# The feed-forward loop of a two-layer kernel: a new order of work on every engine, and three PSUM banks for each up product instead of two

### Which function is being tuned?

```python
def rmsnorm(x):
    return x * jax.lax.rsqrt(jnp.mean(x * x, axis=-1, keepdims=True) + 1e-06)
def activation_quant(x):
    scale = 127.0 / jnp.clip(jnp.max(jnp.abs(x), axis=-1, keepdims=True), EPS, None)
    return jnp.clip(jnp.round(x * scale), -128, 127) / scale
def bitlinear(x, w):
    xn = rmsnorm(x)
    return jnp.einsum('bsi,oi->bso', activation_quant(xn), weight_quant(w))   # weights: -1, 0, 1 times a scale
h = jax.nn.silu(bitlinear(x, w1)) * bitlinear(x, w2)        # D_FF = 2048
return bitlinear(h, w3)
...
x = x + jnp.tanh(g_xattn[0]) * _L0_xattn_ref(_layernorm(x, axis=-1), ctx_2048, ctx_2048, ...)
x = x + jnp.tanh(g_ffn[0]) * _L0_ffn_ref(_layernorm(x, axis=-1), L0_ffn_w1, L0_ffn_w2, L0_ffn_w3)
x = x + jnp.tanh(g_xattn[1]) * _L1_xattn_ref(...)
x = x + jnp.tanh(g_ffn[1]) * _L1_ffn_ref(...)
```

### What does the change do?

The loop is written as one list of calls per engine (`row_block`), with the same arithmetic. The tail of a row block (last product, square, sums, scale, rounding, cast) moves into the next call, between the first steps of the next block: VectorE's `h_scale` comes after two products, ScalarE's silu of a slice comes ahead of the square of the slice before it, and the plane tanh comes ahead of the last silu. The statistics of x are made three blocks ahead and the scale two blocks ahead. Each up product has three PSUM banks by turns instead of two (six in all, where four were used), and the small per-row values and `xc` have two or four homes. VectorE takes the largest value of h over two slices at once, so in two instructions per block instead of four. GpSimd makes `xc` with one instruction instead of two and `he` with one instead of two, for which VectorE makes one more small value, `s_sq`; GpSimd's empty semaphore steps (`fence`) fall away. SyncE starts the transpose of a block one iteration later in its list and stores a row block one iteration later. The hardware loops on ScalarE and GpSimd are written out. What `+` lines replace and the code above shows is left out below.

```diff
-        psA, psB, psO, psX = core.bank[0:4:2], core.bank[1:4:2], core.bank[6], core.bank[7]
+        NUP = 3
+        psA, psB, psO, psX = core.bank[0:3], core.bank[3:6], core.bank[6], core.bank[7]
...
+            def row_block(n):
+                if n >= 1:
+                    h_turn(n - 1, (n - 1) % 2)
+                if n == 2:
+                    sp.wait_ge(s["bias_made"], 1)
+                    sp.dma_start(core.gb_d.rearrange("(p c) -> p c", c=EC), br[:]).then_inc(s["bias_out"], 16)
+                if n >= 2:
+                    turn_n(n - 2)
                 if n + 2 < NT:
                     sp.wait_ge(s["plane_sub"], n + 1)
                     load_planes(n + 2, n % 2)
-                if 2 <= n < NKV + 4:
-                    stage_weights(n - 2)
+                if 3 <= n < NKV + 5:
+                    stage_weights(n - 3)
...
             def statistics(n):
+                st.start(n)
+                if n >= 1:
+                    dve.wait_ge(s["mv"], n)
+                st.link(dve.bn_stats(stats[:], x_tile(n)))
+                dve.bn_aggr(mv[:, n % 2, :], stats[:]).then_inc(s["mv"], 1)
+            def scale(n):
...
                 dve.wait_ge(s["y"], n)
-                dve.tensor_scalar(cq[:], rm[:], r2[:], QMAX, ALU.mult, ALU.mult).then_inc(s["cq"], 1)
+                dve.tensor_scalar(cq[:], rm[:], r2[:, n % 2:n % 2 + 1], QMAX, ALU.mult, ALU.mult).then_inc(s["cq"], 1)
+                q = n % 4
+                dve.tensor_scalar(sa[:, q:q + 1], m[:], w_scale[:, 0:1], None, ALU.mult)
+                ch.link(dve.tensor_scalar(sbb[:, q:q + 1], m[:], w_scale[:, 1:2], None, ALU.mult))
+                dve.tensor_scalar(s_sq[:, q:q + 1], sbb[:, q:q + 1], sbb[:, q:q + 1], 1.0 / FF, ALU.mult, ALU.mult).then_inc(s["sab"], 1)
                 assert ch.n == NCH, ch.n
...
-            def product(n, p, k):
-
-                dve.wait_ge(s["sil"], NSL * n + k + 1)
-                dve.wait_ge(s["b_mm"], NSL * n + k + 1)
-                dve.tensor_tensor(h[:, p, k * SL:(k + 1) * SL], sil[:, k % 2, :], psB[k % 2][:], ALU.mult).then_inc(s["h"], 1)
-                dve.wait_ge(s["h"], NSL * n + k + 1)
-                dve.tensor_reduce(hmax[:, p, k:k + 1], h[:, p, k * SL:(k + 1) * SL], AX.X, ALU.max,
+            def product(n, k):
+
+                p, i = n % 2, NSL * n + k
+                dve.wait_ge(s["sil"], i + 1)
+                dve.wait_ge(s["b_mm"], i + 1)
+                dve.tensor_tensor(h[:, p, k * SL:(k + 1) * SL], sil[:, k % 2, :], psB[i % NUP][:], ALU.mult).then_inc(s["h"], 1)
+
+            def h_maximum(n, half):
+
+                p = n % 2
+                dve.wait_ge(s["h"], NSL * n + 2 * half + 2)
+                dve.tensor_reduce(hmax[:, p, half:half + 1], h[:, p, 2 * half * SL:2 * (half + 1) * SL], AX.X, ALU.max,
                                   apply_absolute_value=True).then_inc(s["hmax"], 1)
...
+            def row_block(n):
+                p = n % 2
+                if n >= 1:
+                    product(n - 1, 3)
+                    h_maximum(n - 1, 1)
+                    h_sums(n - 1, 1 - p)
+                if n < NT:
+                    product(n, 0)
+                    if n + 3 < NT:
+                        statistics(n + 3)
+                    product(n, 1)
+                if n >= 1:
+                    h_scale(n - 1, 1 - p)
+                if n < NT:
+                    h_maximum(n, 0)
+                    product(n, 2)
+                    if n + 2 < NT:
+                        scale(n + 2)
+                if n >= 1:
+                    h_cast(n - 1, 1 - p)
+                if n >= 2:
+                    residual(n - 2, p)
...
             statistics(0)
+            statistics(1)
             last_spread()
             scale(0)
-            dequantise(0, 0)
-            statistics(1)
+            statistics(2)
...
-                pc.link(pool.tensor_scalar(veps[:], mv[:, 1:2], LN_EPS, None, ALU.add))
-                fence(pool, s["pool_fence"])
-                pc.link(pool.tensor_tensor(rstd[:], veps[:], core.neg_half[:, 0:1], ALU.pow))
-                pc.link(pool.tensor_tensor(xc[:], x_tile(n), mv[:, 0:1].to_broadcast([P, E]), ALU.subtract))
-                pool.tensor_tensor(xc[:], xc[:], rstd[:].to_broadcast([P, E]), ALU.mult).then_inc(s["xc"], 1)
+                pc.link(pool.tensor_scalar(veps[:], mv[:, p, 1:2], LN_EPS, None, ALU.add))
+                pc.link(pool.tensor_tensor(rstd[:, p:p + 1], veps[:], core.neg_half[:, 0:1], ALU.pow))
+                if n >= 2:
+                    pool.wait_ge(s["y"], n - 1)
+                pool.tensor_scalar(xc[:, p, :], x_tile(n), mv[:, p, 0:1], rstd[:, p:p + 1], ALU.subtract, ALU.mult).then_inc(s["xc"], 1)
...
-                hc.link(pool.tensor_scalar(hv[:], hs[:], b, b, ALU.mult, ALU.mult))
-                hc.link(pool.tensor_scalar(he[:], hv[:], 1.0 / FF, RMS_EPS, ALU.mult, ALU.add))
+                hc.link(pool.tensor_scalar(he[:], hs[:], s_sq[:, q:q + 1], RMS_EPS, ALU.mult, ALU.add))
                 hc.link(pool.tensor_tensor(r3[:], he[:], core.neg_half[:, 0:1], ALU.pow))
...
+            def row_block(n):
+                if n >= 1:
+                    h_norm(n - 1)
+                if n + 3 < NT:
+                    norm(n + 3)
+                if n < NT:
+                    sum_planes(n, n % 2)
+                if n == 1:
+                    bias_steps()
...
+            def silu(n, k):
+                i, q = NSL * n + k, n % 4
+                act.wait_ge(s["a_mm"], i + 1)
                 if k == 0:
                     act.wait_ge(s["sab"], n + 1)
-                wait_count(act, s["h"], NSL * n + k - 1)
-                act.activation(sil[:, k % 2, :], psA[k % 2][:], ACT.Silu, scale=sa[:, p:p + 1]).then_inc(s["sil"], 1)
+                wait_count(act, s["h"], i - 1)
+                wait_count(act, s["sq"], i - 1)
+                act.activation(sil[:, k % 2, :], psA[i % NUP][:], ACT.Silu, scale=sa[:, q:q + 1]).then_inc(s["sil"], 1)
...
+            def row_block(n):
+                if n >= 1:
+                    square(n - 1, 3)
+                if n < NT:
+                    silu(n, 0)
+                    silu(n, 1)
+                    square(n, 0)
+                    if n + 1 < NT:
+                        x_evac(n + 1, (n + 1) % 2)
+                    square(n, 1)
+                    silu(n, 2)
+                if n >= 1:
                     for q in range(NSL):
+                        h_round(n - 1, (n - 1) % 2, q)
+                if n == 1:
+                    act.wait_ge(s["bias_clip"], 1)
+                    act.activation(ba[:], br[:], ACT.Abs).then_inc(s["bias_sign"], 1)
+                    act.activation(bs[:], br[:], ACT.Sign).then_inc(s["bias_sign"], 1)
+                if n < NT:
+                    square(n, 2)
+                    if n + 2 < NT:
+                        y_round(n + 2)
+                    plane_tanh(n)
+                    silu(n, 3)
...
+                i = NSL * n + k
-                wait_count(pe, s["sil"], NSL * n + k - 1)
+                wait_count(pe, s["sil"], i - NUP + 1)
-                    mm = pe.matmul(psA[k % 2][:], xqT[:, p, c, :], w_up(0, k)[:, c, :], start=(c == 0), stop=(c == EC - 1))
+                    mm = pe.matmul(psA[i % NUP][:], xqT[:, p, c, :], w_up(0, k)[:, c, :], start=(c == 0), stop=(c == EC - 1))
-                wait_count(pe, s["h"], NSL * n + k - 1)
+                wait_count(pe, s["h"], i - NUP + 1)
-                    mm = pe.matmul(psB[k % 2][:], xqT[:, p, c, :], w_up(1, k)[:, c, :], start=(c == 0), stop=(c == EC - 1))
+                    mm = pe.matmul(psB[i % NUP][:], xqT[:, p, c, :], w_up(1, k)[:, c, :], start=(c == 0), stop=(c == EC - 1))
```

More of the change, by code:

```diff
@@ L1071, in phase2 @@
         br, ba, bs = (sb(n, [P, EC]) for n in ("b_br", "b_ba", "b_bs"))
[L1073 to L1077, removed]
+        stats, mv = sb("f_stats", [P, 6]), sb("f_mv", [P, 2, 2])
+        veps, amax, ms, ms_eps, m, rm, cq = (sb("f_" + n, [P, 1]) for n in ("veps", "amax", "ms", "ms_eps", "m", "rm", "cq"))
+        rstd, r2 = sb("f_rstd", [P, 2]), sb("f_r2", [P, 2])
+        sa, sbb, s_sq = sb("f_sa", [P, 4]), sb("f_sb", [P, 4]), sb("f_s_sq", [P, 4])
+        xc, y = sb("f_xc", [P, 2, E]), sb("f_y", [P, E])
         xqT = sb("f_xqT", [P, 2, EC, P], BF16)
@@ L1082, in phase2 @@
         hT = sb("f_hT", [P, 2, FC, P], BF16)
-        hmax, hss = sb("f_hmax", [P, 2, NSL]), sb("f_hss", [P, 2, NSL])
-        hm, hs, hv, he, r3, rb, m3, rm3, c3 = (
-            sb("f_" + n, [P, 1]) for n in ("hm", "hs", "hv", "he", "r3", "rb", "m3", "rm3", "c3"))
+        hmax, hss = sb("f_hmax", [P, 2, 2]), sb("f_hss", [P, 2, NSL])
+        hm, hs, he, r3, rb, m3, rm3, c3 = (
+            sb("f_" + n, [P, 1]) for n in ("hm", "hs", "he", "r3", "rb", "m3", "rm3", "c3"))
         out_s = sb("f_out_s", [P, 2])
@@ L1091, in phase2 @@
         wsum = sb("plane_sum", [P, EC * E])
```

(153 more changed lines are left out.)

### Where does the old version spend its time?

How to read it: one execution, slowest core, us unless ns; L and a number is a source line. 1 busy time by engine, 2 the same in 40 slices (tenths; PEclk the granted TensorE clock), 3 DMA queues, 4 the chain that set the end, 5 groups by cost and what they waited for, 6 DMA issues and landing times. The chain is left out here.

```text
span 1362.5 us, 22354 instructions
## 1 busy us (share of the span) xinstructions
PE 1204.3 (88%) x7097; PEld 936.8 (69%) x7114; DVE 924.1 (68%) x1834; ACT 757.9 (56%) x1768; POOL 627.7 (46%) x636
## 2 busy tenths in 40 slices
PE   3999999999577778747899999999999999999688
PEld 3788888888233333315678888888888888888466
DVE  6678888883667777637667666666666666675375
ACT  3787777763466676636545454554555545455221
POOL 4225888885566666513233333333333333333143
PEclk8999999999789999989999999999999999999989
DMA  6464445432835644430300101010010101000143
GB/s 208 150 227 140 143 160 178 147 110 70 186 70 152 176 128 91 103 103 36 109 24 17 55 8 54 23 54 23 15 47 15 54 23 54 23 16 8 39 132 123
DMA packets 112711, 119.10 MB, mean 87 GB/s; under 512 B 67073, under 2 KB 71169, under 8 KB 112385
## 3 DMA queue, kind: packets, MB, share of 16 engines
q1 hardware_dynamic: 112640, 118.21, 28.7%
HBM read 75.20 MB, written 28.31 MB: 76 GB/s over the span
## 5 line engine op out<-in xcount | busy, mean ns | idle before, releaser
L1876 ACT ACTIVATE pr<-bank,s_nbias,q_scale 128x256 f32<-128x256 f32 x256 | 141.0, 561 | 208.3 <-DVE s_nbias L1709 208.3
L1805 POOL TENSOR_TENSOR pr<-pr,p_rden 128x512 f32<-128x512 f32 x64 | 98.9, 1546 | 193.6 <-DVE p_rden L1713 193.6
L1801 POOL TENSOR_TENSOR q_scale<-q_me,neg_half 128x4 f32<-128x4 f32 x64 | 64.7, 1011 | 122.1 <-DVE q_me L1692 122.1
L1721 DVE TENSOR_TENSOR pT_lo<-bank,pT_hi 128x512 fp32r<-128x512 f32 x128 | 82.3, 684 | 51.3 <-ACT pT_hi L1885 49.6
L1794 POOL TENSOR_TENSOR q_sq<-q_raw 128x512 f32<-128x512 f32 x64 | 67.1, 1048 | 105.6 <-ACT q_raw L1864 105.6
L1713 DVE RECIPROCAL p_rden<-p_den 128x4 f32<-128x4 f32 x64 | 11.4, 178 | 152.0 <-ACT pr L1876 152.0
L438 DVE SCALAR_TENSOR_TENSOR D<-bank,D 128x384 f32<-128x384 f32 x128 | 70.2, 553 | 61.4 <-PE bank L961 53.0
L1937 PE MATMUL bank<-wo_hi,oT_hi 128*128 128x512 f32 x256 | 102.7, 401 | 9.3 <-DVE wo_lo L1658 7.1
L1937 PE MATMUL bank<-wq_hi,a_xT_hi 128*128 128x512 f32 x256 | 106.6, 416 | 1.7 <-DVE a_xT_lo L1677 1.7
L1937 PE MATMUL bank<-wo_hi,oT_lo 128*128 128x512 f32 x256 | 102.0, 399 | 0.0
L1937 PE MATMUL bank<-wo_lo,oT_hi 128*128 128x512 f32 x256 | 101.8, 398 | 0.0
(11 more groups left out here) (288 smaller groups left out, 3741.8 us busy)
## 6 DMA issues: line engine op xcount, KB each, us to landing
w_stage<-in_L_ffn_w SPq DMA_DIRECT2D x48, 512.0 KB, 3.9
w_int_scratch<-w_stage_int SPq DMA_DIRECT2D x24, 256.0 KB, 2.3
x_res<-in_x SPq DMA_DIRECT2D x8, 512.0 KB, 6.3
ctx_in<-in_ctx SPq DMA_DIRECT2D x8, 512.0 KB, 5.7
kT_scratch<-kT_out SPq DMA_DIRECT2D x8, 512.0 KB, 3.5
v_scratch<-v_out SPq DMA_DIRECT2D x8, 512.0 KB, 4.6
planes<-in_L_ffn_pweight SPq DMA_DIRECT2D x16, 256.0 KB, 3.8
planes<-in_L_ffn_nweight SPq DMA_DIRECT2D x16, 256.0 KB, 3.6
```

The lines of the kernel that those rows point to most:

```text
L1721: dve.tensor_tensor(pT_lo[:, j, :], psP[j][:], pT_hi[:, j, :].bitcast(F32), ALU.subtract).then_inc(s["p_lo"], 1)
L1801: pool.tensor_tensor(q_scale[:, p, :], q_me[:], core.neg_half[:, 0:GH], ALU.pow).then_inc(s["q_rs"], 1)
L1805: pool.tensor_tensor(pr[:, GH // 2:], pr[:, GH // 2:], rden[:, GH // 2:].unsqueeze(2).to_broadcast([P, GH // 2, S]), ALU.mult).then_inc(s[ ...
L1876: last = act.activation(pr[:, h, :], psS[h // 2][:, (h % 2) * S:(h % 2 + 1) * S], ACT.Exp, bias=nbias[:, h:h + 1], scale=q_scale[:, p, h:h ...
```

### How long did it take before?

| | before |
|---|---|
| device time, median of 3 | 1364.85 us (1364.48 to 1365.21) |
| the profiled execution's own time | 1364.19 us |
| span in the trace | 1362.5 us |
| PE busy over the span | 1204.3 us (88%) |
| DVE busy | 924.1 us (68%) |
| ACT busy | 757.9 us (56%) |
| POOL busy | 627.7 us (46%) |
| mean granted clock of TensorE | 0.97 |

### What was expected?

Hand-overs in a ring bound the loop; PE's 11.3 us plus about 0.8 us of waits gives 12.1 us per block, so 14 x 2.66 = 37 us off 1364.9 gives 1328 us, range 1316 to 1343 us.

### Did it help?

| | before | after |
|---|---|---|
| device time, median | 1365.03 us | 1312.12 us (1311.56 to 1313.31) |
| profiled span | 1362.5 us | 1309.1 us |
| PE / DVE / ACT / POOL busy over the span | 1204.3 / 924.1 / 757.9 / 627.7 us | 1193.9 / 913.8 / 757.3 / 615.2 us |
| mean granted clock | 0.97 | 0.972 |

What follows compares the result with a forecast made beforehand.

Steps and rivals of the forecast that it cites:

- The cause: Row-block loop: bound by hand-overs in a ring, not by an engine's work; taking those waits apart removes 37 us.
- The third bank: Up products: with three banks PE no longer stands at once behind the last product; no separate size given.
- The floor: Each row block in the loop: PE's work of 11.3 us is the least time after the change.
- VectorE's 11.1 us: Each row block in the loop: DVE's work, set beside PE's 11.3 us and expected to change little.
- The waits that stay: Per row block: about 0.8 us of waits stays, since DVE, ACT and PE remain in a ring of in-order queues.
- The rival, the lower clock: Loop: TensorE drops to 1.2 GHz for six of 14 blocks, kernel near 1390 us; chance of slower 0.04.
- Start and end of the loop: Block 0 with its weight transfers and the serial end of the loop: nothing to 1 us counted there.

### Why the prediction named the right cause and too small a gain

**The cause, right.** The forecast was that the loop is bound by hand-overs between in-order queues, and not by an engine's work, and that the change takes those waits apart. The main cause of the 53 us is the new order of the queues. With the new order and only two PSUM banks per up product the kernel took 1311.9 us; with three banks and the old order it took 1366.1 us, the time of before. One move of the order carries most of it: with only VectorE's statistics of x and its scale (which waits for GpSimd's factor) put back ahead of the first two products, the kernel took 1351.7 us, so 39.6 of the 53 us hang on that place. The Trainium skill, PSUM — Partial Sum Buffer, section Engine vs sequencer instructions, says that the queues of ScalarE, VectorE and GpSimd are strict first in, first out. The trace of that run agrees, as GpSimd's factor started at 454.21 us, 1.1 us after its input was there, behind a sum of planes.

The ring of the kernel before can be followed in its trace, from the last product of one block to that of the next:

```profile
486.56 0.69 DVE L1196 TENSOR_TENSOR f_h<-f_sil,bank 128x512 f32<-128x512 f32 x1
...
488.04 0.16 DVE L1205 TENSOR_REDUCE f_hs<-f_hss 128x1 f32<-128x4 f32 x1
...
490.07 0.31 POOL L1336 TENSOR_SCALAR f_rb<-f_r,f_sb 128x1 f32<-128x1 f32 x1 [0.21 <-POOL f_r L1334]
...
490.87 0.21 DVE L1214 TENSOR_SCALAR f_c<-f_rm,f_rb 128x1 f32<-128x1 f32 x1
...
491.11 2.56 ACT L1425 ACTIVATE f_h<-f_h,f_c 128x512 f32<-128x512 f32 x4 [1.59 <-DVE f_c L1214]
...
494.19 0.67 ACT L1414 ACTIVATE f_sil<-bank,f_sa 128x512 f32<-128x512 f32 x1
...
494.89 0.69 DVE L1196 TENSOR_TENSOR f_h<-f_sil,bank 128x512 f32<-128x512 f32 x1 [2.07 <-ACT f_sil L1414]
...
499.03 0.68 DVE L1196 TENSOR_TENSOR f_h<-f_sil,bank 128x512 f32<-128x512 f32 x1
...
501.08 0.69 DVE L1196 TENSOR_TENSOR f_h<-f_sil,bank 128x512 f32<-128x512 f32 x1
```

That is 14.52 us, the steady block of before. GpSimd's factor and VectorE's scale stand in it (3.07 us from the sum to the roundings), then ScalarE's four roundings, and behind the second product VectorE's maximum, its cast and its scale of x (4.14 us to the third product). In the new order the factor and the scale are out of the ring, and the roundings, now behind the third silu, run beside VectorE's work instead of ahead of it. The other 13 us are not taken apart by a run: that the place of the roundings gave them is only argued, and the cast of 1.60 us in the old ring, which took 1.22 us after, may hold up to 14 x 0.38 = 5 us of them. Nor were the merged instructions of VectorE and GpSimd tested by themselves.

**The third bank, wrong.** The forecast gave it a part ("with three banks, PE no longer stands at once behind the last product"). It is worth nothing in either order. From 376 to 516 us TensorE waited 19.8 us for a product and 10.5 us for a silu because the readers of its banks were late, not because banks were few; with a third bank in the old order it still waited 16.2 us for a product there, and 16.8 us for ScalarE's copy of the transposed x, which came late in the same queue.

**The floor, mis-sized.** The forecast took 11.3 us per block for TensorE, from 22.96 busy us in a window of 30 us times a block of 14.76 us. Two errors: the blocks in that window took 14.53 us, so it was 11.1 us as recorded (two matmuls of that window have no record); and busy time counts the tail of each group of matmuls, 1.03 us for four that start 0.86 us apart when others follow. Counted by starts, the work is 10.8 us. That is 0.5 us in each of 14 blocks, 7 us. VectorE's 11.1 us, which the forecast set beside it, was too high as well: it was busy 28.10 of 30 us after, 10.1 us a block. Of the fall, 0.38 us is the shorter cast and 0.3 us the maxima, two of 1.22 us for four of 0.69 us. The Trainium skill, Perfetto Trace Analysis, section Identifying the Most-Contended Engine, says that matmul busy time is a poor measure of headroom, and names the busy share of weight loads as one of the better ones. The first half agrees, though by little: with a block of 10.80 us for one of 14.53 us TensorE did 1.35 times the work in the same time, and its busy time rose by 1.31 (22.96 to 30.00 us). The second half does not agree here: the weight loads' busy time rose by 1.45 (9.86 to 14.34 us of 30), which is farther off, so the distance of the starts decides.

**The waits that stay, wrong.** This was the larger miss. The forecast added 0.8 us per block for a ring of in-order queues, 11 us in all, without following the ring. Followed in the trace of the changed kernel, from VectorE's second product over ScalarE's four roundings and tanh to the last product and on to the next block's second product, the ring is 10.81 us of work with hand-overs of 0.2 us each, and not longer than TensorE's 10.8 us. So nothing is added. Together 1.3 us x 14 = 18 us: 12.1 us per block was forecast and 10.78 measured, while the start of the loop gave 2 us back; this is the distance from 1328 to 1312 us, and what put the time below the range.

**What holds the loop now.** With half of each down product left out (9.1 us of TensorE's work) the steady block stayed at 10.83 us; with the ring 0.8 us shorter, by a tanh of the planes over 8 columns in place of 1024, it stayed at 10.8 us; with both it fell to 10.35 us. Two limits of one length lie on each other, and the trace gives no reason why they are equal.

**The rival, the lower clock, did not come.** TensorE was busy for all of the 90 us from 420 to 510 us, and the granted clock was 1.00 from 370 to 530 us. The lower clock was in the loop of before: 0.50 from 376 to 380 us, 0.72 from 390 to 396 us (TensorE had been busy 1.04 of the 5 us ahead), 0.76 from 508 to 513 us and 0.72 from 565 to 571 us. With the first blocks, this makes the mean of the 14 blocks 14.76 us where the steady ones took 14.53: about 3 us of the gain.

**Start and end of the loop** took 2.3 us back, where nothing to 1 us was forecast.

### What carries over to other kernels?

When several engines are each about two thirds to three quarters busy and wait for each other, as here, look for an instruction in an in-order queue that waits for a long chain elsewhere while later ones behind it are ready, and move it behind those; more buffers between the engines did nothing for that here. To size the gain, follow the ring of dependencies through each queue by starts in the timeline, add up its work, and set it beside the most loaded engine's work counted by the distance of starts in a dense stretch: here the larger of the two was the block, with no allowance on top, in the steady state (10.8 us) and in the run with the scale put back (13.56 us by the ring, 13.55 measured). The cost of the misplaced wait was the length of the path that it added to the ring, not the idle time in front of the waiting instruction: in that run 1.39 us idle cost 2.75 us a block.

### What did the runs show of the hardware?

VectorE's cast of h and two instructions of GpSimd on the planes, a subtraction and a multiply, got in each other's way before. Of before:

```profile
495.46 1.28 POOL L1342 TENSOR_TENSOR planes<-planes 128x512 f32<-128x512 f32 x1
...
496.22 1.60 DVE L1223 TENSOR_SCALAR f_hq<-f_h 128x2048 bf16<-128x2048 f32 x1
...
496.81 1.90 POOL L1345 TENSOR_TENSOR planes<-planes,plane_w 128x512 f32<-128x512 f32 x1
```

and of after, where they don't overlap:

```profile
454.23 1.22 DVE L1235 TENSOR_SCALAR f_hq<-f_h 128x2048 bf16<-128x2048 f32 x1
...
457.12 1.04 POOL L1347 TENSOR_TENSOR planes<-planes,plane_w 128x512 f32<-128x512 f32 x1
```

The cast was 0.38 us longer and the multiply 0.86 us longer than where they stood alone. The Trainium skill, SBUF — State Buffer, section SBUF: two separate sides, says that a VectorE instruction in a two-port mode and a GpSimd instruction share a pair of ports, which the one that starts first holds to its end while the other waits. The times fit this in both directions: a cast of 1.22 us that ends at 497.82 us would have begun its work at 496.60 us, near the subtraction's end at 496.74 us (the subtraction itself took 1.28 us, as after); and a multiply that waits for the cast's end at 497.82 us and then runs its 1.04 us ends at 498.86 us, and it ended at 498.71. That the cast is in such a mode is not shown by a run; it took 2048 columns in the 1.22 us in which VectorE's maximum took 1024.

GpSimd's one instruction for the normalised x, with two operations and two values per row, took 2.10 us, as much as the two instructions of 1.04 us that it replaced. Writing them as one saved nothing on that engine but the hand-over.
